# First expert tiles laid among the last operations of the attention, and GpSimd's work around them reordered

**Profile.** How to read it: one execution, slowest core, us unless ns; L and a number is a source line. 1 busy time by engine, 2 the same in 40 slices (tenths; PEclk the granted TensorE clock), 3 DMA queues, 4 the chain that set the end, 5 groups by cost and what they waited for, 6 DMA issues and landing times.

```text
span 404.6 us, 14132 instructions
## 1 busy us (share of the span) xinstructions
PE 353.6 (87%) x3564; PEld 300.9 (74%) x3565; DVE 305.0 (75%) x972; ACT 292.7 (72%) x846; POOL 277.2 (69%) x493
## 2 busy tenths in 40 slices
PE   4899999999999999999887679969999999999800
PEld 3477777877778777777666579969999999999800
DVE  5468999999999999999797346636666666668773
ACT  3589999999999999999884446636666666666521
POOL 5513477777777777777553356888878888789772
PEclk9999999999999999999996659989999999999955
DMA  3120133312323101300000211222222222249246
GB/s 87 42 73 26 53 95 95 94 48 69 99 93 87 47 20 47 95 20 21 28 16 23 67 42 40 69 61 74 69 68 72 71 71 67 65 121 277 62 126 185
DMA packets 42570, 29.19 MB, mean 72 GB/s; under 512 B 5443, under 2 KB 39311, under 8 KB 42528
## 3 DMA queue, kind: packets, MB, share of 16 engines
q1 hardware_dynamic: 34848, 18.60, 17.2%
q0 software_dynamic: 4320, 8.53, 6.3%
q10 hardware_dynamic: 3360, 1.57, 1.4%
HBM read 17.53 MB, written 11.62 MB: 72 GB/s over the span
## 4 chain that ended last, share of the span: by engine, by line
PE 61%; DVE 16%; issue 9%; DMA 4%; SPq 2%; ACT 2%; another core or an unknown queue 2%; DVEq 1%; ACTq 0%; POOL 0%; POOLq 0%
PE ps_s L912 14%; PE ps_s L923 12%; PE ps_t L635 10%; PE ps_s L619 5%; PE ps_o L646 4%; PE ps_s L609 3%; DVE mx L1200 3%; DVE sums L1217 2%; PE ps_o L716 2%; PE ps_x L705 2%; PE ps_x L666 2%; PE ps_t L905 2%; DVE gv L1295 2%; PE ps_o L654 2%
## 5 line engine op out<-in xcount | busy, mean ns | idle before, releaser
L567 POOL DMA_INDIRECT results<-eo,didx x71 | 70.9, 999 | 27.4 <-issue 10.7
L912 PE MATMUL ps_s<-xtT,w1c 128*128 128x128 f32 x568 | 79.2, 284 | 4.8 <-DVE xtT L1623 4.8
L963 ACT ACTIVATE pT<-ps_t 77x512 f32<-77x512 f32 x128 | 74.0, 593 | 7.7 <-PE ps_t L635 6.2
L452 POOL DMA_INDIRECT lists<-rows,slots x64 | 66.9, 1045 | 18.0 <-issue 17.6
L635 PE MATMUL ps_t<-identf,pr 128*77 128x128 f32 x512 | 76.5, 285 | 2.5 <-ACT pT L963 2.4
L923 PE MATMUL ps_s<-w2s,hT 128*128 x568 | 76.9, 280 | 0.2 <-ACT hT L1148 0.2
L912 PEld LDWEIGHTS ps_s<-xtT,w1c 128*128 128x128 f32 x568 | 72.3, 199 | 6.2 <-DVE xtT L1623 6.1
L1144 ACT ACTIVATE w1c<-w1s 128x512 f32 x71 | 44.8, 631 | 37.9 <-PE ps_s L912 29.3
L923 PEld LDWEIGHTS ps_s<-w2s,hT 128*128 128x128 f32 x568 | 70.7, 196 | 0.6 <-issue 0.4
L635 PEld LDWEIGHTS ps_t<-identf,pr 128*77 128x77 f32 x512 | 62.3, 154 | 8.6 <-issue 7.0
L1637 DVE TENSOR_TENSOR h<-ps_s,b1T 128x512 f32<-128x512 f32 x71 | 49.0, 690 | 25.6 <-PE ps_s L912 18.8
(11 more groups left out here) (211 smaller groups left out, 622.0 us busy)
## 6 DMA issues: line engine op xcount, KB each, us to landing
xt<-lists SPq DMA_DIRECT2D x71, 66.0 KB
ys<-results SPq DMA_DIRECT2D x14, 256.0 KB, 4.7
xin<-in_x_dram SPq DMA_DIRECT2D x16, 128.0 KB
w1s<-in_L_ffn_W_dram SPq DMA_DIRECT2D x8, 256.0 KB
w2s<-in_L_ffn_W_dram SPq DMA_DIRECT2D x8, 256.0 KB
out_dram<-x SPq DMA_DIRECT2D x5, 256.0 KB, 5.9
cin<-in_ctx_dram SPq DMA_DIRECT2D x16, 77.0 KB
results<-eo,didx POOLq DMA_INDIRECT x71
```

The lines of the kernel that those rows point to most:

```text
L452: nc.gpsimd.indirect_dma_start(lists, bass.IndirectOffsetOnAxis(ap=slots[:, r, s * TOPK + k:s * TOPK + k + 1], axis=0), rows[:, r, s, k, : ...
L567: nc.gpsimd.indirect_dma_start(results, bass.IndirectOffsetOnAxis(ap=didx[:, r:r + 1], axis=0), eo[:, r, :], None, bounds_check=TOPK * NTO ...
L912: last = nc.tensor.matmul(ps_s[:, r, c * P:(c + 1) * P], w1c[:, r, c * P:(c + 1) * P], xtT[:, r, :], start=True, stop=True)
L963: nc.scalar.activation(pT[0:SK, g, :], ps_t[0:SK, g % 2, :], ACT.Copy).then_inc(E[f"t{g}_ready"], 1)
```

**Old kernel.**

| what | value |
|---|---|
| time, median of 3 runs (lowest to highest) | 404.35 us (404.28 to 404.91) |
| the profiled execution's own time | 406.41 us |
| its span in the profile | 404.6 us |
| PE busy | 353.6 us (87%) |
| DVE busy | 305.0 us (75%) |
| ACT busy | 292.7 us (72%) |
| GpSimd (POOL) busy | 277.2 us (69%) |
| PE's part of the chain that ended last | 61% |
| chain: waits for nothing that the profile shows ("issue") | 9% |
| mean granted clock of TensorE | 0.944 |

**Task.**

```python
x = x + attention(layernorm(x), ctx, ctx, mask)      # 16 heads of 8
n = layernorm(x)
g = l2norm(n @ Wp.T) @ l2norm(sim_matrix).T / temperature   # 8 scores
top_v, top_i = top_k(g, 2)
gate = softmax(top_v)
eo[e] = gelu(n @ W1[e] + b1[e]) @ W2[e] + b2[e]      # 128 -> 512 -> 128
out = x + gate[0] * eo[top_i[0]] + gate[1] * eo[top_i[1]]
```

**Modification.** The general steps of the attention end with step 15 on each engine, and the operations of the last steps are written out in an order of their own, with the first tiles among them. `tile(-2)` to `tile(1)` on PE (`-3` to `0` on DVE, `-2` to `0` on ACT) stand between them. The first two tiles' rows are turned into `ps_s` instead of `ps_t`. PE gets four filler matmuls of 512 columns (`keep_busy`), and ACT a one-column Gelu ahead of the first real one. The first table comes earlier on PE and DVE. The last pair's gating, the second table (`DRAINED` from 9 to 16) and the beginning of the loop (`LOOPED` from 27 to 34) come at later tiles. GpSimd's scatters of pair 14 go between returns 0 to 3 and those of pair 15 between returns 16 to 22, each with a fill of 416 columns behind it; the fill behind a return has 336 columns instead of 416. DVE's wait for the last return's issue (`all_given`) is gone.

```diff
-    DRAINED = 9
+    DRAINED = 16
     LOOPED = DRAINED + 18
...
-        pace = sb("pace", [P, 2, 416])
+        pace = sb("pace", [P, 6, 416])
...
+        def turned_rows(j, r):
+            return ps_s[:, 2 + r, 0:P] if known(j) and j < 2 else ps_t[:, r, 0:P]
...
@@ gpsimd
-            steps(pool, step, 0, 17, 5, 13)
+            steps(pool, step, 0, 15, 5, 13)
+            second_power(14, 14)
+            destinations(14, 14)
+            scatter(13, 13, 1, 1)
+            scatter(13, 13, 1, 0)
+            gate_power(14, 14)
+            scatter(13, 13, 0, 0)
+            scatter(13, 13, 0, 1)
...
-                nc.gpsimd.memset(pace[:, m % 2, :], 0.0).then_inc(FE["paced"], 1)
+                nc.gpsimd.memset(pace[:, m % 2, 0:336], 0.0).then_inc(FE["paced"], 1)
             def between(j):
-                if j == 1:
+                if j in (0, 1, 2, 3):
+                    scatter(NP - 2, NP - 2, j // TOPK, j % TOPK)
+                    nc.gpsimd.memset(pace[:, 2 + j, :], 0.0).then_inc(spaced, 1)
+                    if j == 0:
+                        second_power(NP - 1, NP - 1)
+                elif j == 6:
                     gate_power(NP - 1, NP - 1)
-                elif 8 <= j < 12:
-                    scatter(NP - 1, NP - 1, (j - 8) // TOPK, (j - 8) % TOPK)
+                    destinations(NP - 1, NP - 1)
+                elif j in (16, 18, 20, 22):
+                    k = (j - 16) // 2
+                    scatter(NP - 1, NP - 1, k // TOPK, k % TOPK)
+                    pool.wait_ge(spaced, 4)
+                    nc.gpsimd.memset(pace[:, 2 + k, :], 0.0).then_inc(spaced, 1)
...
-            destinations(NP - 1, NP - 1)
...
-            pool.nop(nofuse=True).then_inc(all_given, 1)
@@ tensor (waits left out)
+            def keep_busy(n):
+                for _ in range(n):
+                    nc.tensor.matmul(ps_s[:, 1, :], onesb[:, :], onesb[:, :].unsqueeze(1).to_broadcast([P, 4, P]), start=True, stop=True)
...
-            steps(pe, step, 1, 17, 5, 14)
+            steps(pe, step, 1, 15, 5, 14)
+            gate(13)
+            probs_T(14, 1, 2)
+            scores(15, 15, 1)
+            turn_sums(14)
+            weighted_values(14, 14, 1)
+            probs_T(15, 0, 1)
+            probs_T(15, 0, 0)
+            tables(0)
+            probs_T(15, 0, 3)
+            probs_T(15, 0, 2)
+            project(14)
+            rank(13, 13)
+            keep_busy(3)
+            weighted_values(15, 15, 0)
+            probs_T(15, 1, 1)
+            probs_T(15, 1, 0)
+            tile(-2, -2)
+            keep_busy(1)
+            probs_T(15, 1, 3)
+            tile(-1, -1)
+            turn(14, 14)
+            probs_T(15, 1, 2)
+            gate(14)
+            turn_sums(15)
+            tile(0, 0)
+            weighted_values(15, 15, 1)
+            tile(1, 1)
+            project(15)
+            rank(14, 14)
...
             def between(j):
-                if j == 0:
+                if j == 4:
                     turn(NP - 1, NP - 1)
-                elif j == 2:
+                elif j == 5:
                     gate(NP - 1)
-                elif j == 7:
+                elif j == 14:
                     rank(NP - 1, NP - 1)
...
-            steps(pe, tile, -2, N_TILES, LOOPED, N_TILES - 3, FRING, between)
+            steps(pe, tile, 2, N_TILES, LOOPED, N_TILES - 3, FRING, between)
@@ scalar (after step 15 and the rest of pairs 14 and 15, up to exp_first(15, 1) and expd)
+            tile(-2, -2)
+            probs_out(15, 1, 1)
+            tile(-1, -1)
+            probs_out(15, 1, 0)
+            nc.scalar.activation(warm[:, 1:2], neghalf[:, :], ACT.Gelu)
+            probs_out(15, 1, 3)
+            turned(14)
+            probs_out(15, 1, 2)
+            gated(14, 14)
+            sums_out(15)
+            tile(0, 0)
@@ vector (steps end with 15)
+            chosen_sums(12, 12)
+            tables(0, 7)
...
+            less_maximum(15, 1, 2)
+            table_rows(0)
+            chosen_sum(13, 13)
+            residual(14)
...
+            sum_most(15, 15, 1)
+            tile(-3, -3)
+            second_norm(14, 14)
+            tile(-2, -2)
+            reciprocals(15, 15)
+            reciprocals_wide(15)
+            tile(-1, -1)
+            gates(14, 14)
+            best(14)
...
+            context(15)
+            tile(0, 0)
+            residual(15)
...
-            dve.wait_ge(all_given, 1)
```

More of the change, by code:

```diff
@@ L211, in xattn_moe_kernel @@
         ys = sb("ys", [P, NB // CH, TOPK, CH, D])
-        warm = sb("warm", [P, 1])
-        pace = sb("pace", [P, 2, 416])
+        warm = sb("warm", [P, 2])
+        pace = sb("pace", [P, 6, 416])
         def on_pool(b):
@@ L254, in xattn_moe_kernel @@
                              "tab_ready", "p_step", "bias_step"))
-        exp_ready, all_given = sem("exp_ready"), sem("all_given")
+        exp_ready, spaced = sem("exp_ready"), sem("spaced")
         xt_loaded = [sem(f"xt_loaded{r}") for r in range(FRING)]
@@ L723, in turn_sums, with tile @@
                 last.then_inc(E["recT_done"], 1)
+            def keep_busy(n):
+                for _ in range(n):
+                    nc.tensor.matmul(ps_s[:, 1, :], onesb[:, :], onesb[:, :].unsqueeze(1).to_broadcast([P, 4, P]), start=True, stop=True)
+            ps_u = [ps_t[:, 0, :], ps_t[:, 1, :]]
+            def tile(j, m):
+                if has(j, 2, N_TILES):
+                    r, q = m % 2, (m + 2) % FRING
+                    after_dma(pe, xt_loaded, j + 2, q)
+                    after_tile(pe, FE["xtT_ready"], j)
+                    nc.tensor.transpose(turned_rows(j + 2, r), xt[:, q, 0:D], identf[:, :]).then_inc(FE["xtT_done"], 1)
+                if has(j, 1, N_TILES):
+                    r = (m + 1) % 2
+                    after_tile(pe, FE["xtT_ready"], j + 1)
+                    after_tile(pe, FE["w1c_ready"], j + 1)
+                    after_tile(pe, FE["h_ready"], j - 1)
+                    for c in range(FC):
+                        last = nc.tensor.matmul(ps_s[:, r, c * P:(c + 1) * P], w1c[:, r, c * P:(c + 1) * P], xtT[:, r, :],
+                                                start=True, stop=True)
+                    last.then_inc(FE["up_done"], 1)
+                if has(j, -1, N_TILES):
+                    r = (m - 1) % 2
+                    b = j - 1
+                    e = pe.value_load(tab_w[0:1, b:b + 1] if known(b) else tab_w[0:1, bass.ds(b, 1)],
+                                      min_val=0, max_val=(NE - 1) * F)
+                    after_tile(pe, FE["act_ready"], j - 1)
+                    after_tile(pe, FE["eo_ready"], b - 2)
+                    for c in range(FC):
+                        last = nc.tensor.matmul(ps_s[:, 2 + r, 0:D], hT[:, r, c * P:(c + 1) * P], w2s[:, bass.ds(e + c * D, D)],
+                                                start=(c == 0), stop=(c == FC - 1))
+                    last.then_inc(FE["down_done"], 1)
             def step(J, m):
@@ L893, in _ @@
             pe.wait_ge(wpt_copied, 2)
-            steps(pe, step, 1, 17, 5, 14)
-            pe.wait_ge(tab_ready, 3)
[L897 to L925, removed]
@@ new lines, in _ @@
+            steps(pe, step, 1, 15, 5, 14)
+            after(pe, E["k_ready"], 16)
+            after(pe, E["v_ready"], 15)
+            after(pe, E["rk_ready"], 12, NP - 1)
+            after(pe, E["cT_ready"], 16)
+            after(pe, E["xT_ready"], 15)
+            gate(13)
+            probs_T(14, 1, 2)
+            scores(15, 15, 1)
+            after(pe, E["xn2T_ready"], 13, NP - 1)
+            after(pe, E["x2_ready"], 13)
+            after(pe, E["q_ready"], 15)
+            after(pe, E["cx_ready"], 13)
@@ new lines, in _ @@
+            turn_sums(14)
+            after(pe, E["recT_ready"], 14)
+            after(pe, E["xn2T_ready"], 13, NP - 1)
+            after(pe, E["x2_ready"], 13)
+            after(pe, E["q_ready"], 15)
+            weighted_values(14, 14, 1)
+            probs_T(15, 0, 1)
+            probs_T(15, 0, 0)
+            after_b(pe, E["subA"], NB - 1)
+            tables(0)
+            probs_T(15, 0, 3)
+            probs_T(15, 0, 2)
+            after(pe, E["q_ready"], 16)
+            after(pe, E["cx_ready"], 14)
@@ new lines, in _ @@
+            after(pe, E["recT_ready"], 14)
+            after(pe, E["xn2T_ready"], 13, NP - 1)
+            project(14)
+            after(pe, E["cT_ready"], 17)
+            after(pe, E["xT_ready"], 16)
+            after(pe, E["dots_ready"], 13, NP - 1)
+            after(pe, E["k_ready"], 16)
+            after(pe, E["v_ready"], 15)
+            rank(13, 13)
+            keep_busy(3)
+            after(pe, E["x2_ready"], 14)
+            after(pe, E["q_ready"], 16)
+            after(pe, E["cx_ready"], 14)
@@ new lines, in _ @@
+            after(pe, E["recT_ready"], 14)
+            after(pe, E["xn2T_ready"], 13, NP - 1)
+            weighted_values(15, 15, 0)
+            probs_T(15, 1, 1)
+            probs_T(15, 1, 0)
```

(216 more changed lines are left out.)

**Forecast.** The prediction took TensorE (PE) to bound the kernel almost everywhere except the hand-over from attention to expert tiles. Its terms gave 404.35 - 8 - 2 + 2 = 396.4 us, between 391.5 and 401.5 us.

**After the run.** Change in run time: -2.4%.

| | before | after |
|---|---|---|
| time, median (lowest to highest), 10 runs each | 404.31 us (401.89 to 407.22) | 395.44 us (390.79 to 396.46) |
| ratio after / before, 95% interval | | 0.9762 [0.9725, 0.9799] |
| profiled execution's own time / its span | 406.41 / 404.6 us | 396.39 / 394.6 us |
| PE busy | 353.6 us | 348.3 us |
| mean granted clock of TensorE | 0.944 | 0.976 |

The account below looks back on a forecast made before the run.

Parts of the forecast that it names:

- Half of PE's hole in the hand-over: From attention to expert tiles, 16.4 us of PE work are lost in 30 us; filling half gains 8 us.
- a help for the clock: In the hand-over, filler matmuls on PE were to shorten an idle stretch before the clock falls; no size of its own.
- The wait around tile 10: DVE and ACT stood together 4.35 us at 264.37; the change may remove this or put it elsewhere, counted as 2 us.
- GpSimd's added work: Scatters with fills among the returns, 12 us, 4.2 of it there before; 2 us charged for stalls and a later last return.
- The shorter fill behind a return: On GpSimd, the fill drops from 462 to about 370 ns, giving back 0.09 us a tile, 6 us over 71 tiles.
- The way to the other side: GpSimd falls eight tiles behind, rings wait, PE idles and its clock halves: about 406 us; chance of slower 0.08.

**Why the prediction was right, and where its terms were off.**

**The main cause of the gain is two things of about equal size.** One is a wait of over 4 us at which ScalarE and VectorE stood together while GpSimd issued scatters and returns with little between them. The other is a sooner start of the stream of tiles. With the late GpSimd part alone (scatters later and with a fill behind each, a shorter fill behind returns) the kernel took 399.2 us; with four fills alone and nothing else 400.7 us; the whole change took 395.4 us against 404.3 us.

**The total was right, in part by luck.** I forecast 396.4 us between 391.5 and 401.5 and measured 395.44, ratio 0.9762 [0.9725, 0.9799]. The two gains and what works against them are the ones that the traces show, but all three were counted too small, and the errors cancel: 8 + 2 - 2 = 8 us in the forecast; in the traces a head start of 9.7 us, 4.2 us at the wait, 4.4 us lost again elsewhere and 0.6 us gained behind the last result.

**Half of PE's hole in the hand-over, 8 us: right as a head start, too large as a gain.** Between 210 and 240 us PE did 23.0 us of full-speed work instead of 13.6, and the first result came 9.7 us sooner, counted from the same operation of the attention (6.9 against the earliest trace with an unchanged hand-over). Beside GpSimd's late part alone, the whole change keeps 5.7 us of this at the end of the span, and 3.8 us between the medians (395.4 against 399.2). Of the parts, mixing the tiles into the attention is worth 1.9 us (397.4 without it, medians of two sets of runs), the early table alone 1.5 us (403.2 against 404.7), and the four filler matmuls 0.6 us, which is not clear of noise (396.1 without them). I had named the fillers as a help for the clock. But without them the granted clock was still 1.00 from 220 us on, because real work filled the hole; where the tiles stood behind the attention it was 0.88 and 0.77 with the fillers in. In the kernel before, PE's idle stretches came first and then the low of the two levels, 0.50 of full speed, or 1.2 GHz, from 230 to 240 us, right behind 2 us in which PE did nothing. The Trainium skill, page "TensorE: Matmul & The Clock Gate", section "What's actually happening", puts it that the low level is the default and activity releases it; these traces agree.

**The wait around tile 10, counted as 2 us: the mis-sized term.** From result 9 to result 10 the kernel before took 6.5 us and the changed one 2.3, so 4.2 us. The four fills alone, which add 1.8 us to GpSimd's work, made the kernel 3.9 us faster, and took these 6.5 us to 1.9. Taking the eight fills behind the scatters out of the changed kernel made it 6.5 us slower (401.96 us), with such waits back: results 3 to 4, 17 to 18 and 21 to 22 came 6.6, 5.1 and 5.1 us apart in it. I had counted 2 for a wait that the change "may remove, or put elsewhere"; the runs show that the fill between a scatter and the next return removes it, and the later place of the scatters alone does not. Whether it is the time between the two DMAs or something else about the memset was not tried.

**GpSimd's added work, charged as 2 us: the right sign, no run shows the size, and the fills were misread.** I took a fill behind a scatter as pure cost (462 ns eight times) and counted it against the change. It is what carries half of the gain. The shorter fill behind a return gave back 4.7 us of GpSimd's time (32.8 to 28.1), not 6. The cost is there: the lag from a result to the end of its return grew, to 7.3 us at tile 7 and about 6 us at tiles 20 to 24 where it had been 1.8 us, and apart from the wait the changed kernel loses 4.4 us of its lead between the first result and the last. From 268.9 to 286.9 us its chain of waits runs over GpSimd into the load of a tile, and PE is busy 9.02 of the 10 us from 280 on. But not all of the 4.4 us comes of the added work. From result 10 to 30 the two kernels with the joint wait took 39.7 us, and the five without it and with spaced scatters 41.0 to 42.2 us, the kernel with four fills alone among them (41.5): behind the wait GpSimd's lag was back at its least (1.8 us at tile 10), and a part of what the wait cost seems to come back in this way, a reading that no run took apart.

**The way to the other side,** rings run full and PE's clock halved, did not come: in the changed kernel the lag stayed at 7.3 us or less, about four tiles, and the clock at 1.00 until the last tiles. But the ring of loaded rows was near its end: a load waits until GpSimd has taken the places of the tile eight before, and the rows of tile 12 landed only 0.35 us, those of tile 29 0.8 us before PE turned them, where the kernel before had over 4 us for each from tile 8 to 35.

**What stays open.** What holds ScalarE and VectorE in the joint wait. No load of instructions and no operation of an engine ends where it ends. A tile's load from the lists does: it landed at 268.73 us where ScalarE went on at 268.80, and at 266.16 and 266.21 us in the kernel with the early table alone. Neither engine waits for that load in the program, and no run tried whether there is more to it than chance. Not every pair of close DMAs brings such a wait either: in the kernel before four scatters follow each other with 0.3 us between them from 234.5 us on, without one. The shorter fill behind a return and the wait for the last return that was taken out were not tried alone; the stretch behind the last result got 0.6 us shorter with both, and 0.5 us with the shorter fill and that wait still in.

**What to carry to other kernels.**

Where two other engines stand still together, for no reason in the trace, while GpSimd issues indirect DMAs close behind one another, put a small operation between those DMAs and measure: a memset of half a microsecond, four times, bought 3.9 us here. What it costs shows in how long before their use the rows of the ring are there. Before a head start is counted as a gain, look at what the following stage is bound by; of 9.7 us at the first tile, 5.7 were left at the end beside the kernel with the same GpSimd order. And compare traces from a common operation, not from the start of the span: the unchanged first part alone differed by 4.3 us between them, and even from the common operation the first result of two kernels with the same order up to it differed by 2.9 us.

**What the runs showed of the hardware that was not expected.**

Indirect DMAs issued by GpSimd with 0.3 to 0.4 us from the end of one to the start of the next went with waits of ScalarE and VectorE of 2 to 4.5 us; with a fill between scatter and return, 0.8 us apart, no wait of that kind stood at those tiles. Closeness alone does not bring it: four scatters in a row, 0.3 us apart, had none. The same wait stood at the same operation in two kernels (4.35 and 4.37 us), so it is no chance event. The time of the kernel before moved by 5 us over 10 runs (401.89 to 407.22), and the start of the hand-over in the traces by 4.3 us, with nothing changed ahead of it.
